# A state-space block with a mixture of experts: the loop over groups written out, weights divided on GpSimd, products with C made two units at a time

### Which function is being tuned?

```python
x = resid * rsqrt(mean(resid*resid) + eps) * norm_w
skip = x @ W_skip.T;  x = silu(conv4(x @ W_in.T) + conv_b)      # 512 channels
delta = softplus(x @ W_d1.T @ W_d2.T + b_d2);  A = -exp(A_log)  # A: 512 x 16
Bt = x @ W_Bm.T;  Ct = x @ W_Cm.T                               # 16 states
h = exp(d_t * A) * h + (d_t * x_t) * b_t;  y = sum_n h * c_t    # scan over 256 tokens
y = (y + x * W_D) * silu(skip);  x = layernorm(x0 + x0 + y @ W_out.T)
combine = renormalised top 2 of softmax(x @ gate_w.T)           # 8 experts of 176, one shared of 352
h = silu(x @ w_gate) * (x @ w_up);  out = sum_e combine_e * (h_e @ w_down_e) + shared part
x = layernorm(x + out)
```

### What does the change do?

The loop is gone: every engine's program has all 20 bodies written out. The four pieces of the gate and up weights are loaded at the start into four different places (`hid`, two parts of `pr`, one of `dbx`), right after the first six small weights and ahead of `wout` and `wdn`, and GpSimd makes the high and low parts before its first body. GpSimd's product with C covers two neighbouring units (128x1024) and waits for the scan of the second; where the odd unit is VectorE's, it stays one unit and also starts after the odd unit's slot.

```diff
-            for n in (-2, -1, 0, 1, 2):
-                body(Group(n), n % 2)
-            with eng.Fori(0, (NG - 6) // 2) as it:
-                body(Group(3, it), 1)
-                body(Group(4, it), 0)
-            for n in range(NG - 3, NG + 2):
+            for n in range(-2, NG + 2):
                 body(Group(n), n % 2)
...
+        slack = pr[:].rearrange("p k n t -> p (k n t)")
+        staged = (hid[:], slack[:, 0:FEAT], slack[:, FEAT:2 * FEAT],
+                  dbx[:].rearrange("p r n t -> p (r n t)")[:, 0:FEAT])
...
-                for dst, src in ((wd1, w_d1), (wbc, w_bc), (wd2, w_d2), (bd2, b_d2), (amat, a_log),
-                                 (wdd, w_dd), (wout, w_out)):
+                for dst, src in ((wd1, w_d1), (wbc, w_bc), (wd2, w_d2), (bd2, b_d2), (amat, a_log), (wdd, w_dd)):
                     sp.dma_start(dst[:], src).then_inc(w_in, 16)
-                for dst, src in ((wrt, w_router), (lower, tri)):
+                for n in range(2 * KD):
+                    sp.dma_start(staged[n], (w_gate, w_up)[n // KD][:, n % KD, :]).then_inc(wgu_in[n], 16)
+                for dst, src in ((wout, w_out), (wrt, w_router), (lower, tri)):
                     sp.dma_start(dst[:], src).then_inc(wf_in, 16)
...
-            def load_gates(a, b):
-
-                for n in range(a, b):
-                    if n:
-                        sp.wait_ge(wgu_part, 2 * n)
-                    sp.dma_start(hid[:], (w_gate, w_up)[n // KD][:, n % KD, :]).then_inc(wgu_in, 16)
...
-                def weigh(k):
+                def weigh(k, units):
 
                     n = 2 * (k % PJ)
-                    pool.wait_ge(scan_done, g.count(PAIRS, k + 1))
-                    if k < PJ and k % 2 == 0:
+                    pool.wait_ge(scan_done, g.count(PAIRS, k + units))
+                    if k < PJ:
                         pool.wait_ge(c_in[k // 2], g.count(16, 16))
-                    nc.gpsimd.tensor_tensor(pr[:, k % PR], pr[:, k % PR], Cb[:, n:n + 2, :], ALU.mult)\
-                        .then_inc(cmul_pool, 1)
+                    states = pr[:, k % PR:k % PR + units].rearrange("p k n t -> p (k n) t")
+                    nc.gpsimd.tensor_tensor(states, states, Cb[:, n:n + 2 * units, :], ALU.mult)\
+                        .then_inc(cmul_pool, units)
 
                 for s in range(2 * SLOTS):
                     if "S" in has and s % 2 == 0 and s < 2 * SLOTS - 2:
                         drive(g, par, s // 2 + 1)
-                    if "S" in has and not on_vector(s):
-                        weigh(s)
+                    if "S" in has and s % 2:
+                        weigh(s - 1, 1 if on_vector(s) else 2)
...
+            def split_weights(n):
+
+                whi, wlo = ((wgh, wgl), (wuh, wul))[n // KD]
+                pool.wait_ge(wgu_in[n], 16)
+                nc.gpsimd.tensor_copy(whi[:, n % KD, :], staged[n]).then_inc(wgu_part, 1)
+                pool.wait_ge(wgu_part, 2 * n + 1)
+                nc.gpsimd.tensor_tensor(wlo[:, n % KD, :], staged[n], whi[:, n % KD, :].bitcast(F32),
+                                        ALU.subtract).then_inc(wgu_part, 1)
+
+            for n in range(2 * KD):
+                split_weights(n)
+            pool.wait_ge(wgu_part, 4 * KD)
+            run(body)
```

More of the change, by code:

```diff
@@ L223, in build @@
         w_in = sem("w_in")
-        wgu_in = sem("wgu_in")
+        wgu_in = [sem(f"wgu_in{n}") for n in range(2 * KD)]
         wf_in = sem("wf_in")
@@ L348, in last_reader, with run @@
                     return s, (body + off).count(per, k)
-        def run(eng, body):
-            for n in (-2, -1, 0, 1, 2):
-                body(Group(n), n % 2)
-            with eng.Fori(0, (NG - 6) // 2) as it:
-                body(Group(3, it), 1)
-                body(Group(4, it), 0)
-            for n in range(NG - 3, NG + 2):
+        def run(body):
+            for n in range(-2, NG + 2):
                 body(Group(n), n % 2)
@@ L389, in body @@
                 rows_e = result[:, bass.ds(sp.snap(e.index() * TT), TT), :] if "T" in has else None
-                if g.it is None and g.base == 0:
-                    load_gates(0, KD)
                 if "R" in has:
@@ L401, in body @@
                     sp.dma_start(x1[:, par], rows_g).then_inc(res_in, 16)
-                if g.it is None and g.base == 0:
-                    load_gates(KD, 2 * KD)
                 if "P" in has:
@@ L427, in body @@
                     sp.dma_start(rows_e, ob[:]).then_inc(out_st, 16)
-            run(sp, body)
+            run(body)
             sp.wait_ge(out_st, 16 * NG)
@@ L487, in d1 @@
                         if g.it is None and g.base == -1:
-                            pe.wait_ge(w_in, 16 * 7)
+                            pe.wait_ge(w_in, 16 * 6)
                         pe.wait_ge(xa_done, q.count(2, 2))
@@ L522, in out_proj @@
                         if g.it is None and g.base == 1:
-                            pe.wait_ge(wf_in, 16 * 4)
+                            pe.wait_ge(wf_in, 16 * 5)
                             pe.wait_ge(wgu_part, 4 * KD)
@@ L694, in _ @@
             pe.wait_ge(w0_in, 16 * 5)
-            run(pe, body)
+            run(body)
         @block.scalar
@@ L711, in exp_alog @@
                     if g.it is None and g.base == -1:
-                        act.wait_ge(w_in, 16 * 7)
+                        act.wait_ge(w_in, 16 * 6)
                         af(amat[:], amat[:], ACT.Exp).then_inc(prep_act, 1)
@@ L950, in body @@
                 at(2 * SLOTS)
-            run(act, body)
+            run(body)
         @block.gpsimd
@@ L985, in body @@
                         drive(g, par, s // 2 + 1)
-                    if "S" in has and not on_vector(s):
-                        weigh(s)
+                    if "S" in has and s % 2:
+                        weigh(s - 1, 1 if on_vector(s) else 2)
                 if "P" in has:
                     drive(q, qar, 0)
-            run(pool, body)
+            def split_weights(n):
[8 more added lines that the diff above has]
+            pool.wait_ge(wgu_part, 4 * KD)
+            run(body)
         @block.vector
@@ L1006, in negate_a @@
             def negate_a():
-                dve.wait_ge(w_in, 16 * 7)
+                dve.wait_ge(wf_in, 16 * 5)
                 ts(wout[:], wout[:], 0.5, None, ALU.mult).then_inc(prep_wout, 1)
@@ L1190, in constants @@
                         negate_a()
[L1192 to L1200, removed]
                 def scan(k):
@@ L1232, in body @@
                     (2, "T", lambda: (glu_up(e, 3), glu_gate(e, 4))),
-                    (3, "S", lambda: split_weights(0)),
                     (4, "S", lambda: skip_silu(g, par, 0)),
@@ L1239, in body @@
                     (6, "F", lambda: y_gate(f, qar, 2)),
-                    (6, "S", lambda: split_weights(1)),
                     (6, "T", lambda: glu_gate(e, 6)),
@@ L1263, in body @@
                     (20, "F", lambda: split_x1()),
-                    (20, "S", lambda: split_weights(2)),
                     (20, "P", lambda: conv(1, 1)),
@@ L1280, in body @@
                     (26, "F", lambda: route_top(4)),
-                    (26, "S", lambda: (split_weights(3), weigh(25))),
+                    (26, "S", lambda: weigh(25)),
                     (26, "F", lambda: (route_top(5), route_top(6), route_top(7))),
@@ L1304, in body @@
                 at(2 * SLOTS)
-            run(dve, body)
+            run(body)
 _OUT = (16, 256, 256)
```

### What did one profiled run look like?

The page is one execution under the profiler, slowest core; times in us unless marked ns, Lnnn a source line. Parts: engine busy times, 40 slices in busy tenths (PEclk is TensorE's granted clock), DMA queues, the critical chain, the costliest instruction groups (busy, mean ns, idle before and its releaser), DMA issues.

```text
span 1331.5 us, 23996 instructions
## 1 busy us (share of the span) xinstructions
PE 1191.0 (89%) x7104; PEld 1037.5 (78%) x7104; DVE 1156.4 (87%) x1967; ACT 1020.1 (77%) x2295; POOL 1119.7 (84%) x676
## 2 busy tenths in 40 slices
PE   2555679999999999989998999989999999998987
PEld 1343568989897888879897989879898889887876
DVE  1588889999999899989999899989999999998532
ACT  4563778888989698878988798878989897877332
POOL 0396999999999899979999899989999999999200
PEclk9666789999999999999999999999999999998979
DMA  4421304040402112040403112040404021220000
GB/s 140 154 71 52 119 2 135 6 139 10 134 19 94 61 54 100 14 140 1 144 9 109 46 59 95 26 129 1 144 9 130 23 89 56 66 80 9 8 5 12
DMA packets 36782, 89.64 MB, mean 67 GB/s; under 512 B 4416, under 2 KB 19232, under 8 KB 36512
## 3 DMA queue, kind: packets, MB, share of 16 engines
q1 hardware_dynamic: 35920, 86.83, 20.0%
q10 hardware_dynamic: 720, 1.13, 0.2%
HBM read 83.22 MB, written 4.72 MB: 66 GB/s over the span
## 4 chain that ended last, share of the span: by engine, by line
POOL 41%; issue 27%; PE 15%; DVE 10%; ACT 5%; POOLq 0%; DMA 0%; ACTq 0%; DVEq 0%
POOL pr L980 24%; POOL dbx L970 17%; DVE pr L1215 3%; PE ups L563 3%; PE ops L602 3%; PE gps L563 3%; PE yT L439 2%; DVE dA L1215 1%; ACT dA L832 1%; PE work L492 1%; PE work L497 1%; PE ups L439 1%; DVE work L1030 1%; DVE hid L1156 1%; PE work L467 1%
## 5 line engine op out<-in xcount | busy, mean ns | idle before, releaser
L970 POOL TENSOR_TENSOR dbx<-dx,Bb 128x1024 f32<-128x1024 f32 x256 | 614.4, 2400 | 51.3 <-DVE dx L1059 49.6
L980 POOL TENSOR_TENSOR pr<-pr,Cb 128x512 f32<-128x512 f32 x416 | 530.0, 1296 | 71.7 <-DVE pr L1215 71.7
L832 ACT ACTIVATE dA<-dlt,amat 128x256 f32<-128x256 f32 x1024 | 446.5, 473 | 113.7 <-DVE pr L1227 76.0
L1215 DVE TENSOR_TENSOR_SCAN pr<-dA,dbx 128x512 f32<-128x512 f32 x416 | 496.8, 1212 | 24.5 <-POOL dbx L970 14.9
L439 PE MATMUL yT<-idn,pr 128*128 128x128 f32 x2048 | 311.4, 283 | 37.8 <-POOL pr L980 27.5
L439 PEld LDWEIGHTS yT<-idn,pr 128*128 128x128 f32 x2048 | 253.6, 146 | 77.2 <-POOL pr L980 41.1
L602 PE MATMUL ops<-wdn,hT 128*128 128x256 f32 (+1 forms) x896 | 236.7, 382 | 0.0
L602 PEld LDWEIGHTS ops<-wdn,hT 128*128 128x128 f32 (+1 forms) x896 | 154.7, 191 | 11.3
L1156 DVE SCALAR_TENSOR_TENSOR hid<-ups,comb,hid 128x176 f32<-128x176 f32 (+1 forms) x288 | 108.5, 414 | 37.7 <-PE ups L563 35.3
L563 PE MATMUL ups<-wuh,x1Th 128*128 128x352 f32 x320 | 120.2, 376 | 21.0 <-ACT hT L878 8.2
L563 PE MATMUL gps<-wgh,x1Th 128*128 128x352 f32 x320 | 125.0, 391 | 4.4 <-DVE hid L1144 4.4
(11 more groups left out here) (115 smaller groups left out, 2003.6 us busy)
## 6 DMA issues: line engine op xcount, KB each, us to landing
Bb<-bc_scratch SPq DMA_DIRECT2D x64, 512.0 KB, 4.8
Cb<-bc_scratch SPq DMA_DIRECT2D x64, 512.0 KB, 4.0
xr<-resid_dram SPq DMA_DIRECT2D x16, 256.0 KB, 2.7
x<-resid_dram SPq DMA_DIRECT2D x16, 256.0 KB, 2.7
out_dram<-ob SPq DMA_DIRECT2D x16, 256.0 KB, 4.1
hid<-w_gate_dram SPq DMA_DIRECT2D x2, 880.0 KB, 8.4
hid<-w_up_dram SPq DMA_DIRECT2D x2, 880.0 KB, 4.6
wdn<-w_down_dram SPq DMA_DIRECT2D x1, 1664.0 KB, 9.1
```

Of the source, the lines that this page charges most:

```text
L832: ins = af(dA[m][:, n, :], dlt[:, par, j, :], ACT.Exp, scale=amat[:, j, ns:ns + 1])
L970: nc.gpsimd.tensor_tensor(dbx[:, c % DRING], dx[:, gpar, j, :].unsqueeze(1).broadcast_to([P, QUAD, L]), Bb[:, qd * QUAD:(qd + 1) * QUAD, : ...
L980: nc.gpsimd.tensor_tensor(pr[:, k % PR], pr[:, k % PR], Cb[:, n:n + 2, :], ALU.mult)\
L1215: nc.vector.tensor_tensor_scan(states, decays, dbx[:, c % DRING, n:n + 2, :].rearrange("p n t -> p (n t)"), 0.0, mul, add)\
```

### What were the times without the change?

| | |
|---|---|
| profiled execution | 1333.43 us, span 1331.5 us |
| TensorE matmul busy | 1191.0 us (89%) |
| VectorE busy | 1156.4 us (87%) |
| GpSimd busy | 1119.7 us (84%) |
| ScalarE busy | 1020.1 us (77%) |
| mean granted clock of TensorE | 0.948 |
| instructions on GpSimd | 676 |

### What was expected?

VectorE was taken to set the pace, in a ring of products with C, scan and dbx with nearly full GpSimd. Sum: 1335 - 17 - 12 + 7 - 3 = 1310 us, range 1290 to 1338.

### What happened to the run time?

New time over old: 1.0163, so slower.

The changed kernel takes 1355.47 us (median of four, 1353.89 to 1357.47) against 1334.05 us: ratio 1.0163, 95% interval 1.0140 to 1.0186. The time lies above the predicted range, which ended at 1338 us.

A forecast was written before the change was run, and what follows sets the result against it.

The forecast's parts named there:

- loop written out: Four loop jumps at 4.3 us each lie on the path; writing out the groups removes them: -17 us.
- division moved, start delayed: Weight division leaves VectorE's group 0 for idle GpSimd: -12 us; 3.6 MB loaded ahead of the second group's rows: +7 us.
- products merged: GpSimd's merged products with C save 192 ns on each of 160 pairs, 31 us of GpSimd; counted as -3 us.
- GpSimd isn't what VectorE waits for: I count -3 us: On merged products: VectorE waits only 14.9 us for dbx, so GpSimd's 31 us saving counts as -3 us.
- The rival: Pair's wait for its second scan makes dbx and TensorE's states late: about 1355 us; slower by over 0.3%: chance 0.15.
- its 0.3 us lost in each of 160 pairs: The rival's size: lateness of dbx and TensorE's states loses 0.3 us per merged pair, 48 us in all.
- The saving: GpSimd's merged products: 2 x 1296 - 2400 = 192 ns saved on each of 160 pairs, 31 us of GpSimd.
- The prediction's estimate of 26 us: GpSimd's eight division instructions of 1760 columns before the first dbx, estimated from 1.3 us per 512 columns.
- The delay at the start: 3.6 MB of weights in SyncE's queue delay the second group's input rows by about 10 us, +7 us counted.

### Why was the prediction wrong?

The main cause: merging GpSimd's products two by two costs 44.5 us. With single products put back and the rest of the change kept, the kernel takes 1311.02 us and not 1355.47 us. The parts, by the runs that add them one after the other, against the forecast:

| part | forecast | measured |
|---|---|---|
| loop written out | -17 us | -13.7 us (1334.4 to 1320.7) |
| division moved, start delayed | -12 + 7 = -5 us | -9.7 us (1320.7 to 1311.0) |
| products merged | -3 us | +44.5 us (1311.0 to 1355.5) |

**The step that failed: "GpSimd isn't what VectorE waits for: I count -3 us".** The prediction asked whether the product delays `dbx` and hence the scan, and took the small wait for `dbx` (14.9 us) as its whole price. But a product's reader is TensorE, which sums each unit at a fixed place of its in-order program, three slots behind the scan (a slot is the place of one unit). Behind the sum stand the gate, up and y products whose results VectorE needs. In the kernel before, that sum was just in time: between 260 and 1120 us TensorE's matmuls show no wait for a product (its weight loads 2.6 us), and in the changed kernel 46 of them, 42.4 us. The prediction weighed two full engines, VectorE and GpSimd, but TensorE was the fullest of all in this stretch: 830.1 us busy before, against 819.6 us and 811.8 us. With single products TensorE is idle for 19.5 us of the 860, and with pairs for 55.5 us. VectorE's idle time rose likewise, from 32.2 us with single products to 63.9 us with pairs. Nearly all of that stands in three waits for results of TensorE, direct or through ScalarE, and none of it in a wait for `dbx`.

A further test supports this path but doesn't close it. With the sums, and ScalarE's copies of them, one slot later, TensorE waits 8.6 us for products and not 42.4 us, and pairs cost 15.4 us over single products (1354.2 against 1338.8 us). But the later slot costs 27.8 us by itself, and a kernel with those waits may hide some of the lateness. How the 44.5 us divide between TensorE's path and the rest stays open.

**What makes the product late.** The larger part is the wait for the second scan, the other the width. With single products that wait as a pair does the kernel takes 1336.7 us, 25.7 us over free single products; one wide instruction in place of the two adds 18.8 us. In one pair followed through the trace of the changed kernel, the first unit of a pair came about 3 us later than a single product could have given it.

**The rival was named but priced low in chance.** The prediction's other side was that the pair's wait for its second scan makes `dbx` and the states for TensorE late, with 1355 us. It met the time, but slower by over 0.3% had a chance of 0.15, because the sum looked at the first of the two readers. The size is in part luck: its 0.3 us lost in each of 160 pairs was read from no row, and with its own terms (48 us on 1310 us) the sum is 1358 us. The runs give 44.5 / 160 = 0.28 us. The half on TensorE carries the loss by the waits above; the half on `dbx` is small: the whole-run wait is 18.5 us with pairs and 20.9 us with single products.

**The saving was real and worth nothing.** GpSimd's busy time fell by 22.0 us, 0.14 us for each of 160 pairs. The forecast had 0.192 us from mean durations, but two single products back to back take 2.50 us, and one wide one 2.36 us. GpSimd's idle time ahead of the products grew by more than that, from 47.8 us with singles to 119.2 us.

**The loop: right, a little too large.** The groups across a jump took 76.2 to 76.7 us and those between 72.0 us. Written out, with nothing else changed, all take 72.6 us. The jump's cost is gone, but the forecast took the 72.0 us for the length of every group; the groups between jumps had been that much shorter, and 0.6 us on each gives part of the gain back. In the kernel before, the groups next to the loop, outside it, had taken 72.5 to 72.7 us too. That a gap at the jump lets the next group run faster is an inference. The Trainium skill, "Runtime: NRT & Kernel Launch", section "Instruction fetch mechanics", says that a taken branch out of the fetched window breaks the sequential prefetch and stalls the engine. The trace agrees that a jump is what costs: ScalarE's gaps without a releaser, 17.1 us in four places, are all gone in straight-line code. That the gap is the fetch of instructions, no row shows; the pages count 142 packets in the two instruction queues before and 109 with the loop written out, which fits.

**The division: right, with the gain a little too small.** VectorE spent 23.6 us on it in group 0. With it on GpSimd, group 0 takes 68.0 us and not 83.6 us (-15.6 us where -12 was counted; 1.1 us comes back in group 1). One term was not in the sum: GpSimd's work beside the division had been stretched too, as the last section shows. GpSimd takes 22.2 us for the eight instructions (four of 3.90 us and four of 1.65 us). The prediction's estimate of 26 us doesn't follow from its 1.3 us per 512 columns, which gives 36 us for eight; since GpSimd is idle until about 50 us, nothing hangs on it. The delay at the start came as read from the load queue: the second group's rows reached ScalarE at 24.61 us and not at 17.20 us, and the first group's B and C were ready 5.3 us later in the changed kernel and 6.8 us later with single products (7 was counted).

### What carries over to other kernels?

Before making two instructions of a nearly full engine into one, list every reader of the first result and how far ahead of each the result comes today. An in-order engine that reads it just in time turns the lateness of one operand into lateness of everything queued behind it, also for the engine that sets the pace. Time saved on an engine is worth only what its readers were waiting for; and a sum or a copy cannot be moved one slot later alone, since its own readers in other engines' programs stand at fixed places too (1415.7 us when only the sums moved, and still 27.8 us lost with single products when the copies moved along).

### What did the runs show of the hardware?

Subtracting 1760 columns takes VectorE 1.99 us while GpSimd is idle and 2.94 to 4.03 us while GpSimd works beside it for all or part of the time; one conversion of 1760 columns took 6.85 us and the three others 1.08 to 1.41 us, all four beside GpSimd. The rows of VectorE and GpSimd in the kernel before, at 62 to 69 us and then at 102 to 112 us:

```profile
62.26 1.20 DVE L1197 CAST wgh<-hid 128x1760 fp32r<-128x1760 f32 x1
62.48 3.18 POOL L970 TENSOR_TENSOR dbx<-dx,Bb 128x1024 f32<-128x1024 f32 x1
63.49 4.01 DVE L1199 TENSOR_TENSOR wgl<-hid,wgh 128x1760 fp32r<-128x1760 f32 x1
65.62 3.01 POOL L980 TENSOR_TENSOR pr<-pr,Cb 128x512 f32<-128x512 f32 x1
...
102.69 6.85 DVE L1197 CAST wuh<-hid 128x1760 fp32r<-128x1760 f32 x1
...
106.26 2.35 POOL L970 TENSOR_TENSOR dbx<-dx,Bb 128x1024 f32<-128x1024 f32 x1
109.58 1.99 DVE L1199 TENSOR_TENSOR wul<-hid,wuh 128x1760 fp32r<-128x1760 f32 x1
```

In the second place GpSimd was busy without a pause until 108.6 us and then idle to 114.95 us; the long conversion ended 0.93 us into that pause. Both engines pay: a `dbx` that takes 2.36 us elsewhere took 3.18 us, and a product that takes 1.27 us took 3.01 us. The four rows at 62 us fit two engines that wait for each other's whole instruction: the subtraction ends 1.84 us after the `dbx`, and the product 1.13 us after the subtraction. That is a reading of four rows and was not tested. Beside VectorE's eight instructions five of GpSimd's were stretched in all: they took 15.7 us where 9.6 us is usual. GpSimd takes 3.90 us for the same subtraction, 1.96 times the undisturbed VectorE, and 1.65 us for the conversion. The Trainium skill, "GPSIMD Engine Reference", section "Key points", says that GpSimd shares its SBUF interfaces with VectorE and contends with VectorE instructions that read two SBUF inputs or use a 2-port mode. The subtraction, with two SBUF inputs, agrees: 1.99 us alone and up to twice that beside GpSimd. So do the scan and VectorE's product with C, which read `dA` from PSUM and have one SBUF input: all through the run they take 1.19 to 1.23 us and 0.67 to 0.69 us, whatever GpSimd does. So moving this work to the idle start of GpSimd spared VectorE more than its undisturbed time: it took 23.6 us there, where the shortest rows (1.08 and 1.99 us) would give 12.3 us.
